# A graph network's matrix build: TensorE closes each block for ScalarE, offset loads behind the first products, one-hots of two extras side by side

**Trace summary.** The page is one execution under the profiler, slowest core; times in us unless marked ns, Lnnn a source line. Parts: engine busy times, 40 slices in busy tenths (PEclk is TensorE's granted clock), DMA queues, the critical chain, the costliest instruction groups (busy, mean ns, idle before and its releaser), DMA issues.

```text
span 6689.5 us, 125070 instructions
## 1 busy us (share of the span) xinstructions
PE 4365.5 (65%) x39288; PEld 3352.9 (50%) x39289; DVE 2737.7 (41%) x4741; ACT 1042.8 (16%) x2060; POOL 2013.8 (30%) x2919
## 2 busy tenths in 40 slices
PE   1788888777669898625555555555555567657475
PEld 0566666666559898623333333333333343223275
DVE  8877777765552102323333333333333320120323
ACT  1012233355650000100000000000000000000100
POOL 2433332210000000046666666566666600000000
PEclk6899999988888999855555555555555579989887
DMA  2012333457766898452222222222222259879575
GB/s 74 10 57 72 102 104 113 126 178 221 223 213 253 345 388 337 145 103 62 62 62 64 61 62 61 61 62 61 64 60 63 61 216 418 357 297 418 223 296 193
DMA packets 443170, 1061.56 MB, mean 159 GB/s; under 512 B 127013, under 2 KB 285543, under 8 KB 414216
## 3 DMA queue, kind: packets, MB, share of 16 engines
q1 hardware_dynamic: 390985, 1003.20, 42.2%
q0 software_dynamic: 52096, 57.38, 4.9%
HBM read 815.58 MB, written 244.81 MB: 159 GB/s over the span
## 4 chain that ended last, share of the span: by engine, by line
PE 25%; DVE 20%; issue 19%; another core or an unknown queue 15%; DMA 9%; DVEq 6%; ACT 3%; ACTq 2%; SPq 1%; POOLq 1%; POOL 0%
PE banks L1627 12%; DMA T<-dense_w 8%; DVE X L930 4%; PE banks L1661 3%; DVE T L930 3%; PE banks L1712 2%; DVEq L392 2%; DVE WORK L1048 1%; ACTq L392 1%; PE banks L1599 1%; DVE WORK L1032 1%; PE banks L1597 1%; DVE WORK L1046 1%; PE banks L1653 1%
## 5 line engine op out<-in xcount | busy, mean ns | idle before, releaser
L695 POOL DMA_INDIRECT WORK<-table,idx x1568 | 1531.8, 977 | 1831.2 <-DVE idx L1054 871.3
L1627 PE MATMUL banks<-WORK,T 125*128 125x192 bf16 (+1 forms) x10000 | 833.0, 247 | 63.2 <-DVE WORK L1098 63.2
L1627 PEld LDWEIGHTS banks<-WORK,T 125*128 125x128 bf16 (+1 forms) x10000 | 830.8, 99 | 65.3 <-issue 47.6
L1597 PE MATMUL banks<-WORK 128*128 128x128 bf16 x1568 | 429.0, 274 | 622.3 <-DVE WORK L1048 616.7
L1712 PE MATMUL banks<-T,WORK 125*64 125x391 f32 (+1 forms) x3200 | 575.4, 500 | 228.2 <-DMA T<-dense_w 186.8
L655 POOL TENSOR_TENSOR T<-T 128x6 f32 x1182 | 362.1, 329 | 837.5 <-DVE X L937 693.0
L1661 PE MATMUL banks<-X 128*128 128x125 bf16 x7092 | 547.9, 226 | 63.1 <-DVE X L937 57.7
L1597 PEld LDWEIGHTS banks<-WORK 128*128 128x128 bf16 x1568 | 163.3, 104 | 830.8 <-issue 688.6
L1588 PE MATMUL banks<-W1c,WORK 128*128 128x128 f32 x1568 | 445.2, 432 | 204.5 <-issue 204.0
L1661 PE MATMUL banks<-T 128*128 128x125 bf16 (+1 forms) x7500 | 575.5, 239 | 0.2 <-DVE T L937 0.2
L1661 PEld LDWEIGHTS banks<-T 128*128 128x128 bf16 x7500 | 538.0, 120 | 49.5 <-DVE T L937 41.1
(11 more groups left out here) (369 smaller groups left out, 4723.7 us busy)
## 6 DMA issues: line engine op xcount, KB each, us to landing
T<-dense_c SPq DMA_DIRECT2D x200, 1562.5 KB, 8.3
T<-dense_w SPq DMA_DIRECT2D x200, 782.0 KB, 10.3
T<-dense_w SPq DMA_DIRECT2D x200, 780.5 KB, 10.3
dense_w<-WORK SPq DMA_DIRECT2D x125, 1093.8 KB
WORK<-rel_rows SPq DMA_DIRECT2D x197, 256.0 KB
WORK<-in_eaT SPq DMA_DIRECT2D x392, 128.0 KB
dense_c<-T SPq DMA_DIRECT2D x13, 3125.0 KB, 14.8
dense_c<-ACC SPq DMA_DIRECT2D x12, 3125.0 KB, 15.1
```

The source lines that it names most:

```text
L695: nc.gpsimd.indirect_dma_start(out=g_sb[:, u, c * D:(c + 1) * D], out_offset=None, in_=table, in_offset=bass.IndirectOffsetOnAxis(ap=idx[: ...
L1597: T.matmul(banks[:, v, 0:P], parts[:, v, c, 0:2 * D], hots[:, v, c // 2, :, c % 2], start=c == 0, stop=False, skip_group_check=True)
L1627: last = T.matmul(banks[0:cols, 2 * u + s, 0:3 * D], a_rows[:, u, h * WAYS + s * LO:h * WAYS + s * LO + cols], x123[:, h, :], start=h == 0 ...
```

**Old kernel.**

| what | value |
|---|---|
| median of the runs | 6698.84 us |
| the profiled execution | 6691.35 us, span 6689.5 us |
| TensorE matmul busy | 4365.5 us (65%) |
| VectorE busy | 2737.7 us (41%) |
| ScalarE busy | 1042.8 us (16%) |
| GpSimd busy | 2013.8 us (30%) |
| first and last weight product of the build (L1661) | 195.3 us and 1987.3 us |
| last use of the extras' planes (X) by TensorE | 1502.3 us |

**Task.**

```python
def prop(x):                                   # layer 0, three times; layer 3 once, alike
    msg = (x * norm)[src]
    return segment_sum(msg, dst, num_segments=N) * norm
...
for _ in range(2):                             # layer 2
    msg = edge_weight[:, None] * h[cols]
    h = segment_sum(msg, rows, num_segments=n)
```

**Change tried.** TensorE gives a tiny matmul of a zero column into each block's bank after its last product and signals `block_done`; ScalarE waits for that count alone, instead of for `first_used` and for `more_used` up to an offset that it loads. VectorE and TensorE load the offsets of two units behind the first products of the first of them, no longer ahead of it. In a loop turn with two extras VectorE makes both one-hots and then both products.

```diff
+        none = WORK[:, 7900:7901].bitcast(BF16)[:, 0:1]
...
-                def more(s, x):
-                    quad = quads[:, ds(s & (QRING - 1), 1), :, :].rearrange("p s k t -> p (s k) t")
+                def more_one_hots(s, x):
                     dve.wait_ge(quad_taken, s + 2)
                     dve.wait_ge(more_used, s + 1)
-                    one_hots(more_planes[:, x, :], 1, quad[:, 0:3, :]).then_inc(more_hots, 1)
+                    one_hots(more_planes[:, x, :], 1, quad_of(s)[:, 0:3, :]).then_inc(more_hots, 1)
+
+                def more_weights(s, x):
                     dve.wait_ge(more_hots, s + 1)
-                    products(more_planes[:, x, :], 1, 0, quad[:, 3:6, :]).then_inc(more_products, 1)
+                    products(more_planes[:, x, :], 1, 0, quad_of(s)[:, 3:6, :]).then_inc(more_products, 1)
...
                             with dve.Fori(begin, past, 2) as s:
-                                more(s, 2 * h)
                                 with dve.If(past > s + 1):
-                                    more(s + 1, 2 * h + 1)
+                                    for j in range(2):
+                                        more_one_hots(s + j, 2 * h + j)
+                                    for j in range(2):
+                                        more_weights(s + j, 2 * h + j)
+                                with dve.Else():
+                                    more_one_hots(s, 2 * h)
+                                    more_weights(s, 2 * h)
...
                 with dve.Fori(0, UNITS // 2) as i:
-                    offs = offs_of(dve, i * 4, 5)
                     for v in range(2):
-                        unit(i * 2 + v, v, offs[2 * v:2 * v + 3])
+                        first_one_hots(i * 2 + v, v)
+                        first_weights(i * 2 + v, v)
+                        if v == 0:
+                            offs = offs_of(dve, i * 4, 5)
+                        mores(offs[2 * v:2 * v + 3])
...
-                past = offs_of(act, n * BATCH + 1, BATCH)
...
-                    act.wait_ge(first_used, n * BATCH + (b + 1 + 2 * SLOTS))
-                    act.wait_ge(more_used, past[b] + SLOTS)
+                    act.wait_ge(block_done, n * BATCH + (b + 1))
...
+                def close(bank):
+                    T.matmul(banks[:, bank, 0:1], iota2[:, :, 0], none, start=False, stop=False, skip_group_check=True).then_inc(block_done, 1)
+
+                def mores(v, offs):
+                    with pe.If(offs[-1] > offs[0]):
...
+                            close(UNIT * v + QUAD * h)
+                    with pe.Else():
+                        for h in range(len(offs) - 1):
+                            close(UNIT * v + QUAD * h)
...
                 with pe.Fori(0, UNITS // 2) as i:
-                    offs = offs_of(pe, i * 4, 5)
                     for v in range(2):
-                        unit(i * 2 + v, v, offs[2 * v:2 * v + 3])
+                        unit(i * 2 + v, v, 2)
+                        if v == 0:
+                            offs = offs_of(pe, i * 4, 5)
+                        mores(v, offs[2 * v:2 * v + 3])
```

More of the change, by code:

```diff
@@ L309, in gnn_kernel @@
         mores_begun = sem("mores_begun")
-        block_copied = sem("block_copied")
+        block_done, block_copied = sem("block_done"), sem("block_copied")
         x_loaded = sem("x_loaded")
@@ L939, in products, with quad_of, first_one_hots, first_weights @@
                                            weights.unsqueeze(2).to_broadcast([P, 3, LO, QUAD]), ALU.mult)
-                def more(s, x):
-                    quad = quads[:, ds(s & (QRING - 1), 1), :, :].rearrange("p s k t -> p (s k) t")
+                def quad_of(s):
+                    return quads[:, ds(s & (QRING - 1), 1), :, :].rearrange("p s k t -> p (s k) t")
+                def more_one_hots(s, x):
                     dve.wait_ge(quad_taken, s + 2)
                     dve.wait_ge(more_used, s + 1)
-                    one_hots(more_planes[:, x, :], 1, quad[:, 0:3, :]).then_inc(more_hots, 1)
+                    one_hots(more_planes[:, x, :], 1, quad_of(s)[:, 0:3, :]).then_inc(more_hots, 1)
+                def more_weights(s, x):
                     dve.wait_ge(more_hots, s + 1)
-                    products(more_planes[:, x, :], 1, 0, quad[:, 3:6, :]).then_inc(more_products, 1)
-                def unit(u, v, offs):
-                    plane, pairs = first_planes[:, v, :], UNIT // QUAD
+                    products(more_planes[:, x, :], 1, 0, quad_of(s)[:, 3:6, :]).then_inc(more_products, 1)
+                pairs = UNIT // QUAD
+                def first_one_hots(u, v):
                     dve.wait_ge(first_used, u * pairs + pairs)
-                    one_hots(plane, pairs, firsts[:, 0, ds(u * pairs, pairs), :, :].rearrange("p b k t -> p (b k) t")).then_inc(first_hots, 1)
+                    one_hots(first_planes[:, v, :], pairs, firsts[:, 0, ds(u * pairs, pairs), :, :].rearrange("p b k t -> p (b k) t")).then_inc(first_hots, 1)
+                def first_weights(u, v):
                     dve.wait_ge(first_hots, u + 1)
                     for h in range(pairs):
-                        products(plane, pairs, h, firsts[:, 1, ds(u * pairs + h, 1), :, :].rearrange("p b k t -> p (b k) t")).then_inc(first_products, 1)
+                        products(first_planes[:, v, :], pairs, h, firsts[:, 1, ds(u * pairs + h, 1), :, :].rearrange("p b k t -> p (b k) t")).then_inc(first_products, 1)
+                def mores(offs):
                     dve.wait_ge(more_used, offs[0] + SLOTS)
@@ L960, in unit @@
                             with dve.Fori(begin, past, 2) as s:
-                                more(s, 2 * h)
                                 with dve.If(past > s + 1):
-                                    more(s + 1, 2 * h + 1)
+                                    for j in range(2):
[5 more added lines that the diff above has]
+                                    more_weights(s, 2 * h)
                 with dve.Fori(0, UNITS // 2) as i:
-                    offs = offs_of(dve, i * 4, 5)
                     for v in range(2):
-                        unit(i * 2 + v, v, offs[2 * v:2 * v + 3])
-                unit(UNITS - 1, 0, offs_of(dve, BLOCKS - 1, 2))
+                        first_one_hots(i * 2 + v, v)
[3 more added lines that the diff above has]
+                        mores(offs[2 * v:2 * v + 3])
+                first_one_hots(dve.snap(UNITS - 1, min_val=0, max_val=UNITS - 1), 0)
+                first_weights(dve.snap(UNITS - 1, min_val=0, max_val=UNITS - 1), 0)
+                mores(offs_of(dve, BLOCKS - 1, 2))
                 end()
@@ L1674, in more, with unit @@
                     last.then_inc(more_used, 1)
-                def unit(u, v, offs):
-                    plane, blocks = first_planes[:, v, :], len(offs) - 1
+                def unit(u, v, blocks):
+                    plane = first_planes[:, v, :]
                     pe.wait_ge(first_hots, u + 1)
@@ L1687, in unit @@
                         last.then_inc(first_used, 1)
-                    with pe.If(offs[blocks] > offs[0]):
+                def close(bank):
+                    T.matmul(banks[:, bank, 0:1], iota2[:, :, 0], none, start=False, stop=False, skip_group_check=True).then_inc(block_done, 1)
+                def mores(v, offs):
+                    with pe.If(offs[-1] > offs[0]):
                         for h, (begin, past) in enumerate(zip(offs, offs[1:])):
@@ L1694, in unit @@
                                         more(s + 1, 2 * h + 1, UNIT * v + QUAD * h)
+                            close(UNIT * v + QUAD * h)
+                    with pe.Else():
+                        for h in range(len(offs) - 1):
+                            close(UNIT * v + QUAD * h)
                 with pe.Fori(0, UNITS // 2) as i:
-                    offs = offs_of(pe, i * 4, 5)
                     for v in range(2):
-                        unit(i * 2 + v, v, offs[2 * v:2 * v + 3])
-                unit(UNITS - 1, 0, offs_of(pe, BLOCKS - 1, 2))
+                        unit(i * 2 + v, v, 2)
+                        if v == 0:
+                            offs = offs_of(pe, i * 4, 5)
+                        mores(v, offs[2 * v:2 * v + 3])
+                unit(UNITS - 1, 0, 1)
+                mores(0, offs_of(pe, BLOCKS - 1, 2))
                 end()
```

**Predicted.** While extras last, VectorE and TensorE were taken to nearly balance, ScalarE mostly waiting; later ScalarE waits for stores. Pairs +120, VectorE's load -40 and the late part -30 sum to +50: 6750 us, range 6640 to 6830.

**After the run.** Change in run time: +1.2%.

The changed kernel takes 6784.34 us (6774.91 to 6800.89) beside 6704.26 us before: a ratio of 1.0121, interval 1.0103 to 1.014, so 80 us slower.

The account below looks back on a forecast made before the run.

Parts of the forecast that it names:

- The mechanism: VectorE's extras loop: with two planes a block, the second one-hot waits for TensorE and no product is made meanwhile.
- TensorE's second extra: First term of a pair's time in the long runs: TensorE's work on the second extra, 1.16 of about 3.4 us.
- The terms for the pairs: Extras' loop: 106 pairs lose 85 us, 39 units with two and two extras 23, the rest perhaps 12; together +120.
- The load of offsets on VectorE: VectorE's queue: 85 waits cost 110.7 us; behind the first products about 0.5 us of each is covered, about 40 us less.
- The late part: After 1500 us, without extras: ScalarE waits for the stores, and one load less should give some 30 us.
- two gains: About 40 us from VectorE's moved load of offsets and some 30 us from ScalarE's dropped load after 1500 us.
- the loss: New order in pairs of extras on VectorE: together +120 us.
- The strongest rival: Rival in the four-plane run: pairs need two GpSimd columns at once, which come late; over 6750 us; no chance given.

**Why the prediction was right, and where its terms were off.**

**The outcome and its main cause.** 6750 us was forecast, slower, in a range of 6640 to 6830; 6784 was measured. The main cause is the rewritten loop over extras on VectorE, which in a turn with two extras (a pair) makes both one-hots and then both products: with that whole loop put back and all the rest of the change kept the kernel took 6672.49 us, 112 us less. The other way round, that loop alone on the kernel before cost 108 us (6806.35 us).

**The mechanism was the one forecast.** The prediction said that the second one-hot of a pair has to wait for a plane, since a block's extras have only two, and that no product is made meanwhile. The trace shows it: VectorE's waits for TensorE ahead of the extras' one-hots rose from 15.0 to 146.6 us up to 1500 us, both one-hots of a pair start 0.31 us after TensorE's matmuls on the plane end, and TensorE then stands idle for 1.02 us. With four planes instead of two for each block, in a loop unrolled to four extras, the kernel took 6662.81 us; with the same unrolled loop and two planes it took 6813.45 us. The planes alone are worth 150 us in that loop.

**The size in long runs.** About 3.4 us for a pair was forecast, up from 2.54; 3.26 was measured, a loss of 0.7 us. Of its terms, TensorE's second extra took 0.97 us instead of 1.16, and VectorE's two operations up to TensorE's start 1.06 instead of 1.17; from the end of TensorE's matmuls to the one-hot it took 0.31 us, where the forecast had 0.15, a term that none of its rows shows. By block 30 of the 625 the changed kernel was 49.7 us late, by block 120 75.1 and by block 330, about where the extras end, 95.1, with what the loads and the closing matmul did up to there. The loop itself had lost 103 us by then against the kernel with the loop put back (which was 7.8 us early), and 86 us alone on the kernel before. The terms for the pairs added up to 120 us.

**The load of offsets on VectorE.** That moving it behind the first products would hide 0.5 us of it, 40 us in all, is the term that failed. VectorE's idle time put down to no one ("issue") ahead of its one-hots up to 1500 us was 145.5 us before and 145.5 us after; only its place changed. With the old loop in both kernels it was 144.1 us with the loads in their old place and 154.7 with them moved. The trace of one unit shows why: before, the queue's instructions that lead into the extras' loop passed under the two products (0.08 us idle behind them); with the load ahead of these instructions the extra's one-hot waits 0.80 us, and the two idle times of the unit add up to 1.15 us as before. By difference, the moved loads of VectorE and TensorE together are worth 6684 - 6672 = 12 us over the whole build, taken from the run with the closing matmul alone (0.9961 to 0.9985 of before) and the run with all but the loop (0.9942 to 0.997). These intervals overlap, so that a gain is not shown.

**The late part.** Some 30 us less was forecast, from ScalarE's load. Between blocks 330 and 625 the changed kernel gained 95.1 - 80.2 = 15 us. The closing matmul and signal alone, with which ScalarE loads no offsets, made the kernel 14 us faster (ratio 0.9973, 0.9961 to 0.9985), and gained in the late part alone. Half of the forecast came, for this reason: behind the last extras, up to the end of the build, ScalarE's time put down to no one ("issue") ahead of its copies, in which its load stood, fell from 74.6 to 5.4 us, but its waits for TensorE rose from 86.9 to 129.2 us and those for the stores from 23.8 to 28.5. Most of what the load left free is waited for otherwise.

So two gains were put too high, by 30 to 40 and by 15 us, and the loss by some 25 us (17 to 34 for the loop itself): +50 us was forecast, +80 measured. That these errors in part cancel is luck, and so is that a second cost, which the prediction did not have, hardly shows in the sum.

**What the prediction did not have.** The new loop has this second cost. With the order inside a pair put back, but the choice between a pair and a single extra left at the head of the loop, the kernel still took 6774.49 us; with the choice back in the middle, 6672.49. That form costs 102 us with the old order. Ahead of each pair VectorE then shows a gap of 0.44 us, and a pair takes 2.85 instead of 2.54 us; 591 extras make at least 296 turns of the loop, and 296 x 0.31 is 92 us. How it comes about stands in the trace: from the start of the last product of a pair to the next one-hot VectorE's queue works through the loop's jump, the branch and a wait for 0.99 us, against 0.68 us with the branch in the middle, and the one product of 0.55 us cannot cover that. Which of these instructions costs how much was not tried apart. In the changed kernel this cost lies beneath the wait for planes, and two products behind each other (1.00 us) cover most of it: with four planes, where the waits for TensorE fell from 146.6 to 38.9 us, a gap of 0.22 us is left ahead of a turn. The two costs therefore do not add, and taking away one alone, the order, gained 10 us.

**The strongest rival fell.** The trace puts 88.1 us of VectorE's waits down to GpSimd, which fetches two columns for a pair. But with four planes and the same GpSimd program the kernel was 36 us faster than before, and in the changed kernel GpSimd had fetched 87 columns when the 81st extra's one-hot started at 337.27 us.

The build ends 80.2 us later in the profiled execution, the difference of the medians; the spans differ by 100 us, since the part behind the build took 20 us longer there, with the same 22180 matmuls at the same granted clock of 0.71. That is the spread of single executions: the profiled one was 13 us below the median before and 7 us above it after.

**What to carry to other kernels.**

Producing in batches wants buffers for two batches: when a batch is as large as the ring, the producer stops until the consumer has emptied it, and then the consumer stops (3.26 us a pair with two planes, 2.09 with four). In short loops place branches so that each has an instruction of its own running ahead of it (102 us here), and judge a reordering together with the control flow it needs. A load moved within one engine's queue isn't a load saved.

**What was not expected of the hardware.**

- In the long runs of extras, jump and branch of VectorE's loop left at most 0.13 us ahead of a one-hot when each stood behind a product of 0.55 us of its own, and a gap of 0.44 us when both stood behind one. The Trainium skill says in "Perfetto Trace Analysis", section "Per-engine timelines", that a sequencer goes on to the next instruction once it has pushed one to the engine's wait queue. The trace agrees: in the kernel with the old loop put back, the branch in the middle, the one-hot at 331.59 starts before the product ahead of it ends (331.12 + 0.55 = 331.67 us).
- A releaser named by the trace can be an engine that merely worked last: in the changed kernel the second one-hot of a pair has GpSimd against its 0.41 us, yet it follows the end of TensorE's matmuls by 0.31 us, exactly as the first, for which TensorE is named, and GpSimd was six columns ahead.
